# Both ends of a fused cross-attention and FFN kernel: rows moved from two queues, a PSUM bank for each row block, the last pass by chunks

## The chip, the cores and the metric

The kernel runs on one core of one Trainium2 chip. The metric is the device time of one execution in microseconds (us). PE is the matmul engine, DVE is VectorE, ACT is ScalarE, POOL is GpSimd, SP is the engine that here issues DMAs only. ACT can issue DMAs too; SP and ACT each have their own queue of them.

## The reference

x is (8, 256, 512), ctx is (8, 256, 512); 256 rows are 32 heads of 8 rows. All is float32.

```python
def xattn(k, v, q, ssm_kernel, D, head_dim):          # k = v = ctx, q = layernorm(x)
    kv = jnp.einsum('bhil,bhjl->bijhl', k_, v_)        # pairs (i, j) of the 8 rows of a head
    y = irfft(rfft(kv, 1024) * rfft(ssm_kernel, 1024))[..., :512]   # causal convolution along l
    out = y + kv * D
    return jnp.einsum('bijhl,bhil->bjhl', out, q_)     # sum over i
x = x + xattn(ctx, ctx, layernorm(x), ssm_kernel, D, 8)
gate, up = split(layernorm(x) @ w_gate_up.T)           # 512 -> 2 x 2048
x = x + (silu(gate) * up) @ w_down.T                   # 2048 -> 512
```

## The kernel before

**Tiling.** The rows are cut into 8 steps of 4 heads (32 rows of each of the 8 batches). A step is two row blocks (`bb` = 0, 1) of 128 rows: 4 batches by 32 rows, 512 columns. In `x`, `ctx` and `out` a block's 128 rows lie in 4 runs of 32 rows, and the kernel moves a block by 4 DMAs of 64 KB, one a batch.

**Attention, by head `g`.** The convolution is a product with Toeplitz matrices on PE. They are read with overlap (`load_toep`, `toeplitz`) from `kpad`, a DRAM scratch that the kernel first writes from `kp`, the reversed and padded `ssm_kernel` with D added at lag 0. POOL's `pair_products(g)` multiplies the row pairs of the transposed context `cT` into `kv[g % 2]` (two instructions: 1024 and 128 elements a partition). PE's `convolve(g, j)` makes output block j = 0 to 3 from j+1 products of 128x128 by 128x288 (10 a head, two PE instructions each) in PSUM bank `Y_BANK + j % 2`. ACT's `evac_y(g, j)` copies it to SBUF. DVE's `products(g)` multiplies it by the normalised query, and `reduce(g)` sums. From head 10 on (`few`), fewer products are used.

**Feed-forward, by pass.** 32 passes: 4 tiles of two steps by 8 groups of 256 inner columns. A pass has four runs of 12 matmuls `gate_up(p, c, up)` (L960; float32 split in a high and a low part, three products) for chunks c = 0, 1, and the next slot holds its `down(p, place)` (L981): four row blocks, each 2 chunks x 3 matmuls into bank `D_BANK + i % 2`, added to `acc` by DVE's `add_down`. Between them ACT takes silu and rounds (`round_a`), DVE multiplies (`multiply`), POOL makes the low part (`split_a`).

**Order.** Every engine runs one loop over slots s = 0 to 41, written out by hand. Slot s has head s (while s < 32) and pass s - 9. Slots 0 to 8 therefore hold attention alone; the first pass begins in slot 9. Transposes on PE share two PSUM banks (`T_BANK`) in one fixed order (`t_order`): each waits until the one two before it has been read out. Among them: context `c` (read by ACT `evac_c`), query `q`, attention output `o`, hidden rows `h` (ACT `round_h`, DVE `split_h`) and, in the first 8 passes, weights `w` (ACT `round_w`, DVE `split_w`). `hT` of a step must be split before the first `gate_up` of its tile.

**Start.** SP issues, in order: 8 DMAs of ctx step 0, the write of `kpad` once `kp` stands, the Toeplitz matrix of head 0 once `kpad` is written, 8 DMAs of x step 0, head 1's matrix, the differences, then 8 + 8 DMAs of step 1, 4 weight loads, head 2's matrix. PE runs 10 and 28 transposes of `ident` (`warm`) around the first context transposes.

**End.** In slot 41 PE has only `down(31, 0..3)`: block by block, both chunks of each; it waits for the low part of chunk 1 first. SP then stores steps 6 and 7 by 16 DMAs, each behind the `added` count of its block.

Of the kernel before, what the change touches and what calls it, by code (L numbers as in the profile page):

```python
# [5 lines left out]
P = 128  # L6
# [8 lines left out]
def xattn_ffn(nc, x, ctx, ssm_kernel, skip, w_gate_up, w_down, out):  # L15
# [70 lines left out]
    with ExitStack() as stack:  # L86
# [54 lines left out]
        x_loaded = [sem(f"x_loaded{i}") for i in range(BB)]  # L141
        toep_loaded = [sem(f"toep_loaded{i}") for i in range(2)]
# [81 lines left out]

# [24 lines left out]

        def context_of(s):

            n = s // STEP_HEADS + 1
            return n if s % STEP_HEADS == 2 and n < STEPS else None

        def averaged(s):


            n = s // STEP_HEADS + 1  # L260
            return n if n < STEPS and s % STEP_HEADS == (1 if n < ACC_STEPS else 2) else None
# [81 lines left out]
        def _(sp):  # L343
            def load_rows(n):
                for bb in range(BB):
                    if n > 0:
                        sp.wait_ge(t_ready, t_done("c", n - 1, bb))
                    for b in range(BLOCK_BATCHES):
                        sp.dma_start(batch_of(cnat[:, bb, :], b), batch_rows(ctx, n, bb, b)).then_inc(c_loaded[bb], 16)  # L349
# [3 lines left out]
            def load_x(n):  # L353
                if n >= ACC_STEPS:
                    sp.wait_ge(stored, ROW_INC * BB * (n - ACC_STEPS + 1))
                for bb in range(BB):
                    sp.wait_ge(x_loaded[bb], ROW_INC * n)
# [69 lines left out]
            for s in range(SLOTS + 1):  # L427
# [21 lines left out]
                for n in range(STEPS):  # L449
                    second = n % TILE_STEPS if end[n] < len(PASSES) - 1 else 0  # L450
                    if end[n] == p - 1 - second:
# [3 lines left out]
            sp.wait_ge(stored, ROW_INC * STEPS * BB)  # L455

        @block.gpsimd
        def _(pool):
# [10 lines left out]
            def pair_products(g):  # L469
                n, k = divmod(g, STEP_HEADS)  # L470
                if g > 1:
# [3 lines left out]
                if k == 0:  # L475
                    pool.wait_ge(c_evac, (n + 1) * BB)
                c = head_view(cT, k, CW)
                o = kv[g % 2][:, :].rearrange("p (a w) -> p a w", w=PAIRS)
                od = o[:, :, 0:DIAG * HD].rearrange("p a (d i) -> p a d i", i=HD)
                step_a = STEP_HEADS * CW  # L480
                nc.gpsimd.tensor_tensor(od, _pattern(c, [(step_a, JB), (0, DIAG), (1, HD)]),  # L481
                                        _pattern(c, [(step_a, JB), (1, DIAG), (1, HD)]), ALU.mult)
                nc.gpsimd.tensor_tensor(o[:, :, DIAG * HD:PAIRS], c[:, :, 0:DIAG], c[:, :, DIAG:2 * DIAG],
                                        ALU.mult).then_inc(kv_ready, 1)
# [22 lines left out]
            pair_products(0)  # L507
# [22 lines left out]
        def _(act):  # L530
            def evac_y(g, j):
                if few(g):
                    bank, done = (0, 0, 1, 0)[j], (1, 3, 5, 6)[j]
                else:
                    bank, done = j % 2, j + 1
# [3 lines left out]
                y = ps[:, Y_BANK + bank, 0:B * PAIRS].rearrange("p (b w) -> p b w", w=PAIRS)  # L539
# [83 lines left out]
            for s in range(SLOTS):  # L623
# [49 lines left out]
                if closing(s) is not None:  # L673
                    round_h(closing(s))
                if p is not None:
                    round_a(p, 1)
        @block.vector
        def _(dve):
# [35 lines left out]
            def query_deviation(n):  # L714
                for bb in range(BB):
                    dve.wait_ge(x_loaded[bb], ROW_INC * (n + 1))
# [61 lines left out]
            def add_down(p, place):  # L778
                q = None if p is None else block_at(p, place)
                if q is None:  # L780
# [4 lines left out]
                nc.vector.tensor_tensor(to, ps[:, D_BANK + i % 2, :], to, ALU.add).then_inc(added, 1)  # L785

            dve.wait_ge(kp_loaded, 32)
# [17 lines left out]
            for s in range(SLOTS + 1):  # L805
# [30 lines left out]
                if closing(s) is not None:  # L836
                    split_h(closing(s))
                if p is not None:
                    multiply(p, 1)
                if multiplied_in(s) is not None:  # L840
# [11 lines left out]
        def _(pe):  # L852
# [13 lines left out]
            def transpose_c(n):  # L866
                for bb in range(BB):
                    pe.wait_ge(c_loaded[bb], ROW_INC * (n + 1))
# [23 lines left out]
            def convolve(g, j):  # L892
                if j == 0:
                    pe.wait_ge(toep_loaded[g % 2], toep_count(g))
                    pe.wait_ge(kv_ready, g + 1)
                wait(pe, y_evac, y_at[g] + j - 1)
                for d in range(j + 1):
                    src = kv[g % 2][:, (j - d) * B * PAIRS:(j - d + 1) * B * PAIRS]
                    ins = nc.tensor.matmul(ps[:, Y_BANK + j % 2, 0:B * PAIRS],  # L899
# [93 lines left out]
            warm(10)  # L993
            transpose_c(0)
            warm(28)
            for s in range(SLOTS + 1):
                g, p, last = head_of(s), pass_of(s), pass_of(s - 1)

# [48 lines left out]
                if closing(s) is not None:  # L1047
                    transpose_h(closing(s))
                if p is not None:
                    gate_up(p, 1, 1)  # L1050
                down(last, 3)
# [28 lines left out]
```

## Time and profile before

| | |
|---|---|
| time, median of 3 runs | 747.94 us (747.74 to 748.52) |
| the profiled execution: its time | 747.16 us |
| its span, first to last instruction | 745.4 us |
| PE busy | 722.3 us (97%) |
| DVE, ACT, POOL busy | 409.1, 242.6, 237.3 us |
| mean granted TensorE clock | 1.000 |

The time holds 1.76 us beside the span. The page shows busy time of each engine; what sets the end in a stretch of the run is read from the waits there.

### The profile page before, as it was taken

The page shows a single profiled execution, that of the slowest core. Times are in us where ns is not written, and L with a number is a line of the kernel's source. Part 1 is how long each engine was busy: PE and PEld are TensorE (multiplying, and loading weights), DVE is VectorE, ACT ScalarE, POOL GpSimd, SP SyncE. Part 2 cuts the span into 40 slices and gives each one's busy share as a digit, 9 for nine tenths or more (in the row PEclk, how much of TensorE's full clock was granted, in tenths as well). Part 3 has the DMA queues.
Part 4 walks back from the last instruction along what each step waited for, and adds up shares of the span by engine and source line. Part 5 has one row for each costly group of instructions (what it writes and reads, how often), then busy time and mean ns, then how long its engine had stood idle before and what let it go on. Part 6 is the DMA issues. An engine that isn't in the chain of part 4 may idle for free.

```text
span 745.4 us, 9223 instructions
## 1 busy us (share of the span) xinstructions
PE 722.3 (97%) x3342; PEld 590.0 (79%) x3342; DVE 409.1 (55%) x517; ACT 242.6 (33%) x687; POOL 237.3 (32%) x198
## 2 busy tenths in 40 slices
PE   8996999999999999999999999999999999999996
PEld 7674788878888878888888888888888888888884
DVE  3879687675675644747455564756544532222222
ACT  3555544444344332333233232332332111111110
POOL 3424243422442424442344233532441111211210
PEclk9999999999999999999999999999999999999999
DMA  4342676675756956754555555645544455455522
GB/s 148 107 128 68 204 276 224 199 262 209 247 183 208 307 206 225 231 181 135 192 193 187 205 194 156 230 137 170 194 180 169 170 198 197 173 213 219 224 76 56
DMA packets 55053, 139.43 MB, mean 187 GB/s; under 512 B 7552, under 2 KB 27008, under 8 KB 46816
## 3 DMA queue, kind: packets, MB, share of 16 engines
q1 hardware_dynamic: 50304, 113.60, 45.4%
q10 hardware_dynamic: 4704, 25.23, 8.8%
q8 instruction: 27, 0.44, 0.2%
q14 instruction: 18, 0.15, 0.1%
HBM read 109.25 MB, written 29.56 MB: 186 GB/s over the span
## 4 chain that ended last, share of the span: by engine, by line
PE 87%; DVE 4%; issue 3%; SPq 2%; ACT 2%; DMA 1%; POOL 1%; POOLq 0%; DVEq 0%; ACTq 0%
PE ps L960 46%; PE ps L981 22%; PE ps L911 11%; PE ps L863 5%; PE ps L899 3%; DMA toep<-kpad 1%; DVE oT L712 1%; DVE xn L741 1%; DVE prod L690 0%; DVE prod L694 0%; SPq L422 0%; SPq L359 0%; SPq L349 0%; SPq L415 0%; DVE acc L785 0%
## 5 line engine op out<-in xcount | busy, mean ns | idle before, releaser
L960 PE MATMUL ps<-hT_hi,gu_hi 128*128 128x512 f32 x512 | 213.3, 417 | 0.0
L504 POOL TENSOR_TENSOR a_lo<-a_full,a_hi 128x512 fp32r<-128x512 f32 x64 | 82.8, 1293 | 373.8 <-ACT a_hi L602 373.8
L960 PE MATMUL ps<-hT_hi,gu_lo 128*128 128x512 f32 x512 | 200.5, 392 | 0.0
L960 PE MATMUL ps<-hT_lo,gu_hi 128*128 128x512 f32 x512 | 199.8, 390 | 0.0
L785 DVE TENSOR_TENSOR acc<-ps,acc 128x512 f32<-128x512 f32 x128 | 88.0, 688 | 102.9 <-PE ps L981 102.9
L776 DVE TENSOR_TENSOR a_full<-ps,a_full 128x512 f32<-128x512 f32 x64 | 44.2, 691 | 164.3 <-PE ps L960 164.3
L960 PEld LDWEIGHTS ps<-hT_hi,gu_lo 128*128 128x128 f32 x512 | 96.1, 188 | 20.8
L960 PEld LDWEIGHTS ps<-hT_lo,gu_hi 128*128 128x128 f32 x512 | 96.3, 188 | 20.4
L960 PEld LDWEIGHTS ps<-hT_hi,gu_hi 128*128 128x128 f32 x512 | 96.2, 188 | 20.4 <-DVE hT_lo L763 0.2
L981 PE MATMUL ps<-d_hi,a_hi 128*128 128x512 f32 x256 | 105.1, 411 | 1.4 <-POOL a_lo L504 1.4
L543 ACT ACTIVATE ysb<-ps 128x256 f32<-128x256 f32 x128 | 49.8, 389 | 158.0 <-PE ps L911 126.3
L981 PE MATMUL ps<-d_hi,a_lo 128*128 128x512 f32 x256 | 100.0, 390 | 0.0
L981 PE MATMUL ps<-d_lo,a_hi 128*128 128x512 f32 x256 | 99.6, 389 | 0.0
L602 ACT ACTIVATE a_hi<-a_full 128x512 fp32r<-128x512 f32 x64 | 40.7, 636 | 147.1 <-DVE a_full L776 147.1
L595 ACT ACTIVATE a_full<-ps 128x512 f32<-128x512 f32 x64 | 38.3, 598 | 144.5 <-PE ps L960 144.5
L481 POOL TENSOR_TENSOR kv<-cT 128x1024 f32<-128x1024 f32 x32 | 60.7, 1897 | 42.0 <-DVE prod L699 33.0
L712 DVE TENSOR_REDUCE oT<-prod 128x256 f32<-128x2048 f32 x32 | 72.9, 2278 | 0.2
L911 PE MATMUL ps<-kv,toep 128*128 128x288 f32 x220 | 67.7, 405 | 0.0
L690 DVE TENSOR_TENSOR prod<-ysb,qT 128x1024 f32<-128x1024 f32 x32 | 47.0, 1470 | 33.2 <-ACT ysb L545 33.2
L981 PEld LDWEIGHTS ps<-d_hi,a_hi 128*128 128x128 f32 x256 | 48.1, 188 | 11.9 <-POOL a_lo L504 1.8
L981 PEld LDWEIGHTS ps<-d_hi,a_lo 128*128 128x128 f32 x256 | 48.1, 188 | 10.2
L981 PEld LDWEIGHTS ps<-d_lo,a_hi 128*128 128x128 f32 x256 | 48.1, 188 | 10.0
(61 smaller groups left out, 754.6 us busy)
## 6 DMA issues: line engine op xcount, KB each, us to landing
gu_hi<-gu_parts SPq DMA_DIRECT2D x24, 1024.0 KB, 6.5
gu_lo<-gu_parts SPq DMA_DIRECT2D x24, 1024.0 KB, 8.9
d_hi<-d_parts SPq DMA_DIRECT2D x24, 512.0 KB, 3.5
d_lo<-d_parts SPq DMA_DIRECT2D x24, 512.0 KB, 4.5
wnat<-in_L_ffn_w_gate_up SPq DMA_DIRECT2D x32, 256.0 KB, 3.4
gu_parts<-gu_hi ACTq DMA_DIRECT2D x8, 1024.0 KB, 3.9
gu_parts<-gu_lo ACTq DMA_DIRECT2D x8, 1024.0 KB, 6.8
toep<-kpad SPq DMA_DIRECT2D x22, 192.0 KB, 2.9
```

Of the source, the lines that this page charges most:

```text
L481: nc.gpsimd.tensor_tensor(od, _pattern(c, [(step_a, JB), (0, DIAG), (1, HD)]), _pattern(c, [(step_a, JB), (1, DIAG), (1, HD)]), ALU.mult)
L504: nc.gpsimd.tensor_tensor(lo, a_full[:, c, 0:columns(p)], hi.bitcast(F32), ALU.subtract).then_inc(a_split, 1)
L543: nc.scalar.activation(od[:, :, :, 0:HD], yd, ACT.Copy)
L595: nc.scalar.activation(a_full[:, c, 0:columns(p)], ps[:, GATE_BANK, 0:columns(p)], ACT.Silu).then_inc(silu_done, 1)
L602: nc.scalar.activation(a_part[p % 2][0][:, c * TILE:c * TILE + columns(p)], a_full[:, c, 0:columns(p)], ACT.Copy).then_inc(a_hi, 1)
L690: nc.vector.tensor_tensor(_pattern(prod[:, :], [(sp, JB), (st, DIAG), (2, HD)]), _pattern(y, [(YW, JB), (QW, DIAG), (1, HD)]), _pattern(q, ...
L712: nc.vector.tensor_reduce(o, p, AX_XY, ALU.add).then_inc(reduced, 1)
L776: nc.vector.tensor_tensor(a, ps[:, UP_BANK, 0:columns(p)], a, ALU.mult).then_inc(product_done, 1)
L785: nc.vector.tensor_tensor(to, ps[:, D_BANK + i % 2, :], to, ALU.add).then_inc(added, 1)
L911: return nc.tensor.matmul(ps[:, Y_BANK + bank, 0:w], t_block, x_block, start=start, stop=stop, skip_group_check=True)
L960: ins = nc.tensor.matmul(ps[:, UP_BANK if up else GATE_BANK, 0:columns(p)], w_gu[w % 2][a][:, at:at + P], hT_cols(b, steps[0], 0, columns( ...
L981: ins = nc.tensor.matmul(ps[:, D_BANK + i % 2, :], a_part[p % 2][a][:, c * TILE + q * P:c * TILE + (q + 1) * P], w_d[w % 2][b][:, c * 512: ...
```

## The change

1. **Start.** `ssm_kernel` is loaded by SP instead of ACT. Block 0 of ctx step 0 stays with SP (4 DMAs), block 1 goes to ACT (4 DMAs), as does x step 0, now one DMA a block. The Toeplitz matrix of head 0 comes in two halves. ctx and x of step 1 are one DMA a block. The rest of SP's order stays.
2. **First pairs.** The pair products of head 0 are made by DVE instead of POOL, ahead of the query's statistics; POOL's products of head 1 wait for the normalised query. The statistics of query step 1 move from slot 1 to the start.
3. **Warm-up.** 8 and 6 float32 matmuls on a zeroed tile instead of 10 and 28 transposes; the first 8 no longer wait for `ident`.
4. **Banks.** Heads 0 to 9 convolve into four banks, `Y_BANK`, `Y_BANK + 1`, `D_BANK`, `D_BANK + 1`, one for each j; block j waits only for block j of the head before.
5. **Two late transposes.** `transpose_h` with its `round_h` and `split_h` in slots 12 and 16 goes behind `gate_up(p, 1, 1)`, `round_a(p, 1)` and `multiply(p, 1)`; in slots 20, 24, 28 and 32 it stays ahead.
6. **Last pass.** `down_last`: four banks, chunk 0 of all four blocks, then chunk 1 of all four.
7. **Last rows.** Step 6 is stored by one DMA a block; block 0 of steps 6 and 7 goes by SP, block 1 by ACT.

```diff
+        def y_bank(g, j):
+            return (Y_BANK, Y_BANK + 1, D_BANK, D_BANK + 1)[j]
+        def d_bank(p, i):
+            return D_BANK + (i % 2 if p < len(PASSES) - 1 else i - blocks_to[p])
+        def closing_behind(s):
+            return closing(s) if s - LAG < GROUPS else None
...
-            for bb in range(BB):
-                for b in range(BLOCK_BATCHES):
-                    sp.dma_start(batch_of(cnat[:, bb, :], b), batch_rows(ctx, 0, bb, b)).then_inc(c_loaded[bb], 16)
+            sp.dma_start(k_loaded, ssm_kernel).then_inc(kp_loaded, 16)
+            for b in range(BLOCK_BATCHES):
+                sp.dma_start(batch_of(cnat[:, 0, :], b), batch_rows(ctx, 0, 0, b)).then_inc(c_loaded[0], 16)
...
-            load_toep(0)
-            for bb in range(BB):
-                for b in range(BLOCK_BATCHES):
-                    sp.dma_start(batch_of(acc_of(0, bb), b), batch_rows(x, 0, bb, b)).then_inc(x_loaded[bb], 16)
+            sp.dma_start(toep[0][:, 2 * P:L], toeplitz(0, 2 * P, 2 * P)).then_inc(toep_near, 16)
+            sp.dma_start(toep[0][:, 0:2 * P], toeplitz(0, 0, 2 * P)).then_inc(toep_loaded[0], 16)
...
+            sp.wait_ge(added, blocks_to[-1] - 3)
+            sp.dma_start(block_rows(out, STEPS - 2, 0), acc_of(STEPS - 2, 0)).then_inc(stored, 16)
+            sp.wait_ge(added, blocks_to[-1] - 1)
+            for b in range(BLOCK_BATCHES):
+                sp.dma_start(batch_rows(out, STEPS - 1, 0, b), batch_of(acc_of(STEPS - 1, 0), b)).then_inc(stored, 16)
...
# POOL
+                if g == 1:
+                    pool.wait_ge(q_normed, BB)
-            pair_products(0)
...
# ACT
-            act.dma_start(k_loaded, ssm_kernel).then_inc(kp_loaded, 16)
             act.dma_start(dcol, skip.rearrange("(h o) -> h o", o=1)).then_inc(kp_loaded, 16)
+            for b in range(BLOCK_BATCHES):
+                act.dma_start(batch_of(cnat[:, 1, :], b), batch_rows(ctx, 0, 1, b)).then_inc(c_loaded[1], 16)
+            for bb in range(BB):
+                act.dma_start(acc_of(0, bb), block_rows(x, 0, bb)).then_inc(x_loaded[bb], 16)
...
+            act.wait_ge(added, blocks_to[-1] - 2)
+            act.dma_start(block_rows(out, STEPS - 2, 1), acc_of(STEPS - 2, 1)).then_inc(stored, 16)
+            act.wait_ge(added, blocks_to[-1])
+            for b in range(BLOCK_BATCHES):
+                act.dma_start(batch_rows(out, STEPS - 1, 1, b), batch_of(acc_of(STEPS - 1, 1), b)).then_inc(stored, 16)
...
# DVE
+            dve.wait_ge(c_evac, BB)
+            multiply_pairs(nc.vector, 0)
             query_deviation(0)
             normalise_query(0)
+            dve.wait_ge(q_normed, BB)
+            query_deviation(1)
...
# PE
-                wait(pe, y_evac, y_at[g] + j - 1)
+                wait(pe, y_evac, y_at[g] + j + 1 - LB)
...
-                    nc.tensor.transpose(ps[:, GATE_BANK, 0:P], ident[:, :], ident[:, :])
+                    nc.tensor.matmul(ps[:, GATE_BANK, 0:P], oT[:, 0:P], oT[:, 0:P], start=True, stop=True)
+            def down_last(p):
+                w, i = PASSES[p][0], blocks_to[p]
+                pe.wait_ge(d_loaded[w % 2], 32 * ((w - GROUPS) // 2 + 1))
+                pe.wait_ge(y_evac, y_at[H])
+                for c in range(CHUNKS):
+                    pe.wait_ge(a_split, CHUNKS * p + c + 1)
+                    for q in range(BB * TILE_STEPS):
+                        if c == 0 and q < 2:
+                            pe.wait_ge(added, i + q - 1)
+                        for n, (a, b) in enumerate(PARTS):
+                            ins = nc.tensor.matmul(
+                                ps[:, d_bank(p, i + q), :], a_part[p % 2][a][:, c * TILE + q * P:c * TILE + (q + 1) * P],
+                                w_d[w % 2][b][:, c * 512:(c + 1) * 512],
+                                start=c == 0 and n == 0, stop=c == CHUNKS - 1 and n == 2)
+                        if c == CHUNKS - 1:
+                            ins.then_inc(d_ready, 1)
...
-                if closing(s) is not None:
-                    transpose_h(closing(s))
+                if closing_ahead(s) is not None:
+                    transpose_h(closing_ahead(s))
                 if p is not None:
                     gate_up(p, 1, 1)
+                if closing_behind(s) is not None:
+                    transpose_h(closing_behind(s))
                 down(last, 3)
```

## Rows read from the trace of the kernel before

**Rows 1.** Windows: from:to, length, busy us of each engine (instructions), granted clock, DMA.

```profile
0.00:11.85 11.85, 9.25 (x47) 8.79 (x47) 2.60 (x7) 3.23 (x6) 3.56 (x12) 1.00 0.42 130
11.85:84.26 72.41, 62.05 (x290) 45.59 (x288) 58.51 (x79) 39.65 (x145) 25.29 (x23) 1.00 0.35 110
84.26:268.30 184.04, 181.15 (x908) 150.38 (x908) 125.62 (x159) 76.77 (x198) 64.78 (x52) 1.00 0.67 229
268.30:732.40 464.10, 464.10 (x2079) 380.83 (x2077) 218.88 (x270) 122.85 (x338) 142.36 (x111) 1.00 0.53 187
732.40:745.40 13.00, 5.76 (x25) 4.43 (x24) 3.46 (x5) 0.06 (x1) 1.26 (x1) 0.98 0.32 81
```

**Rows 2.** Waits of PE, whole span: total us, times, longest us.

```profile
PE ps L863 <- DVE d_lo L768: 2.9, 2, 1.5
...
PE ps L899 <- ACT ysb L545: 2.2, 4, 1.0
...
PE ps L981 <- POOL a_lo L504: 1.4, 1, 1.4
```

**Rows 3.** Timeline of SP's queue at the start: start us, us, instruction.

```profile
0.74 3.64 SPq L415 DMA_DIRECT2D cnat<-in_ctx  x8
...
6.62 3.68 SPq L422 DMA_DIRECT2D acc<-in_x  x8
```

**Rows 4.** DMA issues from 0 to 30 us: KB each, median us to landing.

```profile
cnat<-in_ctx SPq DMA_DIRECT2D x16, 64.0 KB, 2.0
toep<-kpad SPq DMA_DIRECT2D x4, 256.0 KB, 3.2
...
wnat<-in_L_ffn_w_gate_up SPq DMA_DIRECT2D x4, 256.0 KB, 3.7
...
kpad<-prod SPq DMA_DIRECT2D x1, 80.0 KB, 1.8
...
a_full<-in_L_xattn_D ACTq DMA_DIRECT2D x1, 0.1 KB, 2.2
```

**Rows 5.** Timeline of the start, engines: start us, us, instruction, idle before.

```profile
1.67 1.28 ACT L621 ACT_TABLE_LOAD   x1 [1.67 <-PEq L1069]
...
6.75 2.55 PE L990 MATMUL ps<-ident 128*128 128x128 f32 x11
...
7.95 1.89 POOL L481 TENSOR_TENSOR kv<-cT 128x1024 f32<-128x1024 f32 x1 [6.09 <-ACT cT L563]
...
10.59 1.42 PE L990 MATMUL ps<-ident 128*128 128x128 f32 x10
...
13.73 2.70 DVE L731 TENSOR_SCALAR xn<-acc,meanvar,rstd 128x512 f32<-128x512 f32 x2 [0.90 <-POOL rstd L498]
...
19.94 1.23 DVE L690 TENSOR_TENSOR prod<-ysb,qT 128x1024 f32<-128x1024 f32 x1 [3.52 <-ACT ysb L545]
```

**Rows 6.** Timeline of slot 5: statistics and normalisation of one step, on DVE.

```profile
50.71 1.27 DVE L753 BATCH_NORM_STATS2 stats<-acc 128x6 f32<-128x512 f32 x2
...
53.21 1.00 DVE L741 TENSOR_SCALAR xn<-acc,meanvar,rstd 128x512 f32<-128x512 f32 x2 [0.80 <-POOL rstd L498]
```

**Rows 7.** Timeline of PE: head 2's ten products, and the first pass's first matmul.

```profile
25.34 5.20 PE L899 MATMUL ps<-kv,toep 128*128 128x288 f32 x20 [0.84 <-DMA toep<-kpad]
...
84.26 0.50 PE L960 MATMUL ps<-hT_hi,gu_hi 128*128 128x512 f32 x1
```

**Rows 8.** Timeline of slot 16: the hidden rows of step 3.

```profile
262.47 1.22 PE L863 MATMUL ps<-ident,xn 128*128 128x128 f32 x8 [1.44 <-DVE d_lo L768]
...
263.77 1.29 DVE L763 TENSOR_TENSOR hT_lo<-ps,hT_hi 128x512 fp32r<-128x512 f32 x2 [0.85 <-ACT hT_hi L579]
```

**Rows 9.** Timeline of the end.

```profile
733.86 0.50 PE L981 MATMUL ps<-d_hi,a_hi 128*128 128x512 f32 x1 [1.43 <-POOL a_lo L504]
...
736.27 7.41 SPq L411 DMA_DIRECT2D out<-acc  x16
...
739.63 0.69 DVE L785 TENSOR_TENSOR acc<-ps,acc 128x512 f32<-128x512 f32 x1 [0.67 <-PE ps L981]
```

More of the change, by code:

```diff
@@ L141, in xattn_ffn @@
         x_loaded = [sem(f"x_loaded{i}") for i in range(BB)]
+        toep_near = sem("toep_near")
+        nothing = sem("nothing")
         toep_loaded = [sem(f"toep_loaded{i}") for i in range(2)]
@@ L193, in batch_rows, with block_rows, c_count, x_count @@
             return dram[bb * BLOCK_BATCHES + b, n * STEP_ROWS:(n + 1) * STEP_ROWS, :]
+        def block_rows(dram, n, bb):
+            return dram[bb * BLOCK_BATCHES:(bb + 1) * BLOCK_BATCHES, n * STEP_ROWS:(n + 1) * STEP_ROWS, :]
+        def c_count(n):
+            return sum(16 if m == 1 else ROW_INC for m in range(n + 1))
+        def x_count(n):
+            return sum(16 if m <= 1 else ROW_INC for m in range(n + 1))
         def batch_of(block, b):
@@ L250, in closing, with closing_ahead @@
             return post_of(s) if s >= LAG else None
+        def closing_behind(s):
+            return closing(s) if s - LAG < GROUPS else None
+        def closing_ahead(s):
+            return closing(s) if s - LAG >= GROUPS else None
         def context_of(s):
@@ L260, in averaged @@
             n = s // STEP_HEADS + 1
-            return n if n < STEPS and s % STEP_HEADS == (1 if n < ACC_STEPS else 2) else None
+            return n if 1 < n < STEPS and s % STEP_HEADS == (1 if n < ACC_STEPS else 2) else None
         def few(g):
@@ L347, in load_rows @@
                         sp.wait_ge(t_ready, t_done("c", n - 1, bb))
+                    if n == 1:
+                        sp.dma_start(cnat[:, bb, :], block_rows(ctx, n, bb)).then_inc(c_loaded[bb], 16)
+                        continue
                     for b in range(BLOCK_BATCHES):
@@ L449, in _ @@
                 for n in range(STEPS):
-                    second = n % TILE_STEPS if end[n] < len(PASSES) - 1 else 0
-                    if end[n] == p - 1 - second:
+                    second = n % TILE_STEPS
+                    if end[n] == p - 1 - second and end[n] < len(PASSES) - 1:
                         store_step(n)
@@ L532, in evac_y @@
                 if few(g):
-                    bank, done = (0, 0, 1, 0)[j], (1, 3, 5, 6)[j]
+                    bank, done = Y_BANK + (0, 0, 1, 0)[j], (1, 3, 5, 6)[j]
                 else:
-                    bank, done = j % 2, j + 1
+                    bank, done = y_bank(g, j), j + 1
                 act.wait_ge(y_ready, y_at[g] + done)
@@ L784, in add_down @@
                 to = acc_of(PASSES[p][1][q // BB], q % BB)
-                nc.vector.tensor_tensor(to, ps[:, D_BANK + i % 2, :], to, ALU.add).then_inc(added, 1)
+                nc.vector.tensor_tensor(to, ps[:, d_bank(p, i), :], to, ALU.add).then_inc(added, 1)
+            nc.vector.memset(oT[:, 0:P], 0.0).then_inc(nothing, 1)
             dve.wait_ge(kp_loaded, 32)
@@ L989, in warm @@
                 for _ in range(count):
-                    nc.tensor.transpose(ps[:, GATE_BANK, 0:P], ident[:, :], ident[:, :])
+                    nc.tensor.matmul(ps[:, GATE_BANK, 0:P], oT[:, 0:P], oT[:, 0:P], start=True, stop=True)
[15 more added lines that the diff above has]
+                            ins.then_inc(d_ready, 1)
+            pe.wait_ge(nothing, 1)
+            warm(8)
             pe.wait_ge(ident_ready, 4)
-            warm(10)
             transpose_c(0)
-            warm(28)
+            warm(6)
             for s in range(SLOTS + 1):
                 g, p, last = head_of(s), pass_of(s), pass_of(s - 1)
+                if s == SLOTS:
+                    down_last(last)
+                    continue
                 late = last is None
```

50 lines of the change are left out of this document (31 added, 19 removed).

## The prediction

> **What bounds the kernel now.** I read the windows first [rows 1]. Cut at the first convolution, at the first pass, at the first pass of the second tile and at the last pass, they show five stretches with different limits. From 268.3 to 732.4 us PE is busy for all of 464.1: nothing off PE can gain there, and the change touches no matmul in it. From 84.3 to 268.3 PE idles for only 2.9 us, and the waits [rows 2] name it: two waits of PE on `d_lo`. Before 84.26 PE is busy 62.05 of 72.41 us and VectorE 58.51, so neither is the bound alone; a chain through both is. The first 11.85 us and the last 13.0 hold almost no useful PE work. So what can be had lies in three places: before the first pass, at two transposes, and behind the last pass.
>
> The queue of SP [rows 3] gives the limit at both ends: one issue every 0.46 us (3.64 us for 8, 3.68 for 8), whatever the DMA carries. The last store is issued at 736.27 + 15 x 0.463 = 743.2 [rows 9] and the span ends 2.2 us later, at 745.4; PE was done at 739.6.
>
> **Start: part by part.**
> *ctx and the kernel row.* SP now issues the kernel row and four DMAs, the fourth at 0.74 + 4 x 0.46 = 2.58; ACT issues `dcol` and four, also to 2.58. With 2.0 us to landing [rows 4] both blocks are there at 4.6; before, the second block's last was issued at 3.96 and landed near 5.96. POOL started when both were transposed and copied, at 7.95 [rows 5], 2.0 after that landing. The two blocks now come together, so the second queues behind the first for one copy, about 1.0: `cT` is ready at 7.6. ACT's two x issues and its table load of 1.28 [rows 5] end at 3.96 + 1.28 = 5.2, ahead of the first copy; if the blocks landed sooner, this would be late next.
> *Pairs on VectorE.* 1024 products take VectorE 1.23 [rows 5]; the 128 others are bounded by zero and a second 1.23, and I take 0.25, by size. So `kv` of head 0 stands at K = 9.0. On POOL it began at 7.95 with 1.89 for the large part alone. Bounds for K: 8.3 (nothing queues) and 10.3 (ctx lands as late as before).
> *Toeplitz halves.* `dcol` lands at 2.94 (2.2 [rows 4]), two small VectorE steps bring 3.6, `kpad` 1.8 more, and the near half at most 3.2 after 5.45, hence 8.7: ahead of K, at no cost. Cover gone, the excess would only delay three output blocks that wait for the query anyway.
> *x by ACT.* Block DMAs of 256 KB, issued at 3.04 and 3.50; the nearest row is the 256 KB weight load with 3.7, so they land by 7.2, ahead of K. Cover gone, the statistics start late by the excess.
> *Query.* Statistics to normalised rows took 50.71 to 54.21 in slot 5, 3.5 us [rows 6]; at the start they ended at 13.73 + 2.70 = 16.43 [rows 5], the last instruction stretched from 1.00 to 2.70 while POOL made the pairs of head 1. POOL now waits for the normalised rows, so I take 3.5: ready at 12.5, a gain of 3.9. Queued behind POOL's wait are only the pairs of head 1; at 1.89 + 0.45 they end at 14.9, just when PE has finished head 0. The first products on VectorE move with it, from 19.94 to 16.0. VectorE's second statistics (1.7 us) fall into the gap before them: no cost, cover 1.8 us.
> *Step 1 as four issues, not sixteen.* Twelve issues less take 5.5 us out of SP's queue ahead of the matrix of head 2, for which PE waits 0.84 [rows 7]. Its pairs would have stood about 0.5 before it (19.94 + 2.5 of products + 2.35 on POOL = 24.8 against 25.34), so 0.5 is gained.
> *Four banks.* The `ysb` waits are 2.2 us in 4 [rows 2]. With a bank for each j, block j waits for a copy made a whole head earlier, so they go. One of 0.3 lies in head 1, where PE then waits for head 2's pairs; I take 1.9, between zero (VectorE is late instead) and 2.2. Heads 8 and 9 use the down banks too, but `down` of the first pass comes a slot later and behind copies already made.
> *Warm-up.* PE work moved to idle PE, ahead of K: nothing.
> Sum of the start: 3.9 + 0.5 + 1.9 = 6.3 us, so the first pass begins near 78.0 instead of 84.26. Bounds: 2.6 (K at 10.3 and no gain at the banks or the matrix: 3.9 - 1.3) and 8.0 (K at 8.3, and 1.0 of the statistics' 1.7 out of slot 1).
>
> **Two late transposes.** In slots 12 and 16 the hidden transposes find both banks held until VectorE has split the weights. Behind `gate_up(p, 1, 1)`, 12 matmuls later, the split is long done: 1.45 each. In slot 12 nothing needs the rows soon. In slot 16 the next slot does: before, transposes began at 262.47 and the split ended at 263.77 + 1.29 = 265.06 [rows 8], 2.6 later. Now they begin near 263.8, and ACT and VectorE first do `round_a` and `multiply`, one block of 512 each, 0.69 by the nearest row of that size [rows 9], so the split ends at 263.8 + 2.6 + 0.7 to 1.4 = 267.1 to 267.8. PE has a transpose pair (1.0), 6 down matmuls (0.24 each: 24 from 733.86 to 739.63) and one convolution product (0.5) until then, so stands at 266.7 and waits 0.4 to 1.1. The first `gate_up` starts near 267.5 instead of 268.3: 0.8 gained. Together 2.2; bounds 1.45 (all given back) and 2.9.
>
> **End.** PE idles 1.43 ahead of the last down for the low part of chunk 1 [rows 9]; chunk 0 of four blocks (12 matmuls, 2.8 us) now covers it. The second block waits for the add of the pass before, about 0.2. So the last add ends 1.3 earlier, at 740.32 - 1.3 = 739.0. ACT then issues four stores, the last at 739.05 + 3 x 0.46 = 740.4, and with 2.2 behind it the end is 742.65: 2.75 gained. Five issues on each queue replace 16 on one. The upper bound is 2.9. The bytes: 81 GB/s at a share of 0.32 [rows 1] make some 250 GB/s at full share, so 1.05 MB take 4.2 us from the first add at 736.8: with 2.2 behind, 743.2, still 2.2 gained. Below nothing: chunk by chunk, the first add ends at 736.8, not 736.2; if the stores flowed no faster than before, the end would be 0.6 later.
>
> One page speaks against the two queues. The Trainium skill, DMA: Bandwidth & Descriptors, section Issuing engines are not separate DMA queues, says that DMAs of all issuing engines share the same 16 DMA engines, so that a second issuer only saves issue time, usually small beside the transfer. By it the parts on the queues would bring little, and the time would be that of rival B. The trace disagrees here on the size: 16 issues take 7.41 us and the whole window uses a 0.32 share.
>
> **The sum.** 6.3 + 2.2 + 2.75 = 11.25. Span 745.4 - 11.25 = 734.15; with 1.76 around it 735.9; the profiled execution lay 0.78 below the median of the runs (747.16 against 747.94): 736.7.
>
> **The rivals.**
> *B, the transfers set the pace, not the issue.* For it: ctx, x, `kpad` and the matrix now all fall into 2 to 9 us. Against it: DMA shares of 0.42 before 11.85 and 0.32 at the end [rows 1]. Then K is 10.3 (start 5.0) and the stores lose 0.6: 5.0 + 2.2 - 0.6 = 6.6, time 741.3.
> *C, VectorE takes over.* For it: 58.51 of 72.41 busy; the 1.9 of the banks and 0.5 of the matrix return as waits for VectorE, and slot 17 takes back all of one late transpose. Against it: the `ysb` waits are shorter than VectorE's idle 13.9. Then 3.9 + 1.45 + 2.75 = 8.1, time 739.8.
> *D, slower: the convolutions run at half pace.* The warm-up transposes stood 0.23 us apart at first (11 in 2.55) and 0.14 apart from 10.6 us on (10 in 1.42) [rows 5], though the granted clock reads 1.00, the level of 2.4 GHz, over the whole stretch [rows 1]. The warm-up is cut, and the head loop has idle places. A head's ten products cost 5.2 us [rows 7], so each head at half pace costs 5.2, and from 2.2 heads on all is lost; with four heads 736.7 + 20.8 = 757.5. Against it: PE went on at its pace behind idle times of 1.4 to 1.5 us [rows 2, 8].
> *E, nothing moves,* because the start's gain is waited for again ahead of the first pass and the end ones are transfers: 748.
>
> **Chances.** Forecast 0.64, B 0.12, C 0.18, D 0.03, E 0.03. The forecast's own range is 734.0 to 738.5; with C and the bounds the range is 734.0 to 740.5, leaving B, D, E out (0.18). About 0.2% (1.5 us) is what a measurement can tell from no change: faster is forecast, B and C, 0.94; the same 0.03; slower 0.03.
>
> **What would show it.** First convolution near 9.0, `xn` ready near 12.5, first products near 16.0, first pass near 78; no `ysb` waits of PE; no `d_lo` waits, but one of 0.4 to 1.1 on `hT_lo` near 256; no `a_lo` wait of PE, and 3.6 us from the last add to the span's end instead of 5.1. The prediction is wrong if ctx lands after 5.5, if PE waits for VectorE more than before in slots 1 to 8, or if the stores take over 4 us from the last add.

## The result, and the profile after

The changed kernel takes 754.93 us (median of 4 runs, 754.02 to 755.68); the kernel before took 748.15 beside it (747.74 to 748.52). The ratio is 1.009, 95% interval 1.0073 to 1.0108: slower, by 6.8 us, where 736.7 was forecast. The profiled execution took 754.02 with a span of 752.2, so 1.8 lie around the span, as before.

Windows of the changed kernel, cut as in [rows 1] (first convolution, first pass, near the first pass of the second tile, and near the end of PE's work; the last two cuts do not fall on the same instruction in both kernels):

```profile
0.00:12.08 12.08, 6.05 (x36) 5.70 (x36) 4.17 (x10) 3.01 (x6) 1.26 (x10) 0.97 0.44 136
12.08:90.73 78.65, 65.97 (x289) 50.59 (x289) 57.17 (x79) 39.77 (x145) 24.17 (x23) 0.90 0.35 100
90.73:273.50 182.77, 182.27 (x915) 151.57 (x915) 126.41 (x159) 77.03 (x201) 67.96 (x54) 1.00 0.68 233
273.50:738.00 464.50, 464.40 (x2080) 381.12 (x2079) 218.42 (x271) 122.22 (x335) 139.91 (x109) 1.00 0.54 186
```

The first pass starts at 90.73, 6.47 later than before and 12.8 later than forecast (84.26 - 6.3). From there to the end of the last add it is 651.89 us (90.73 to 742.62), where 656.06 were needed before: the middle gained 4.2. From the last add to the span's end it is 9.6, where it was 5.1. So the gain of the middle is there, and both ends lost: 6.47 - 4.17 + 4.5 = 6.8, the whole difference of the spans. The second window holds more idle PE (12.68 against 10.36), and a granted clock of 0.90, at which the same matmuls keep PE busy for 65.97 us instead of 62.05.

Timeline of the start, changed kernel (start us, us, engine or queue, instruction, idle before and its releaser), to be read against [rows 3] and [rows 5]:

```profile
3.10 1.74 ACTq L667 DMA_DIRECT2D acc<-in_x  x2
...
7.92 1.22 DVE L253 TENSOR_TENSOR kv<-cT 128x1024 f32<-128x1024 f32 x1 [3.22 <-ACT cT L609]
8.71 0.34 SPq L465 DMA_DIRECT2D toep<-kpad  x1
...
9.27 0.69 DVE L774 BATCH_NORM_STATS2 stats<-acc 128x6 f32<-128x512 f32 x1
...
11.88 0.69 DVE L774 BATCH_NORM_STATS2 stats<-acc 128x6 f32<-128x512 f32 x1 [1.93 <-DMA acc<-in_x]
11.88 1.11 SPq L400 DMA_DIRECT2D acc<-in_x  x2
12.08 6.12 PE L968 MATMUL ps<-kv,toep 128*128 128x288 f32 x12 [4.54 <-DMA toep<-kpad]
...
23.16 0.69 DVE L774 BATCH_NORM_STATS2 stats<-acc 128x6 f32<-128x512 f32 x1 [8.26 <-DMA acc<-in_x]
...
25.69 0.69 DVE L774 BATCH_NORM_STATS2 stats<-acc 128x6 f32<-128x512 f32 x1 [1.84 <-DMA acc<-in_x]
...
26.82 1.23 DVE L747 TENSOR_TENSOR prod<-ysb,qT 128x1024 f32<-128x1024 f32 x1
...
29.39 1.89 POOL L253 TENSOR_TENSOR kv<-cT 128x1024 f32<-128x1024 f32 x1 [12.11 <-DVE prod L756]
...
31.24 0.45 POOL L255 TENSOR_TENSOR kv<-cT 128x128 f32<-128x128 f32 x1
...
31.79 6.74 PE L968 MATMUL ps<-kv,toep 128*128 128x288 f32 x20 [5.92 <-issue]
```

`cT` and the pairs came as forecast (pairs from 7.92, `kv` at 9.3). But x step 0, issued at 3.1, holds VectorE until 11.88, and x step 1, issued at 11.88, until 23.16 and 25.69. VectorE stands at its queue's head for it, with the products of head 0 behind: they start at 26.82, 6.9 later than before. The pairs of head 2 wait on POOL for those products, and PE idles 5.92 until they are made (its row names no releaser, but it starts right behind them, at 31.79).

DMA from 0 to 10 us, changed kernel: busy share in slices of 0.25 us (tenths), what was moved, and issues with KB each and the time to landing, to be read against [rows 4]:

```profile
DMA  0000000849997788638411222122222222222235
GB/s 0 0 0 0 0 0 0 156 132 263 230 205 246 271 320 213 172 139 184 119 8 41 100 92 68 55 98 98 106 115 98 100 92 98 98 98 106 106 127 193
...
kpad<-prod SPq DMA_DIRECT2D x1, 80.0 KB, 5.2
```

Once the 64 KB DMAs of ctx are done, from 5.5 us to the issue of the matrix at 8.71, only the two x DMAs and the write of `kpad` are under way. Window over that stretch (the last two numbers are the DMA share and GB/s):

```profile
5.50:8.50 3.00, 2.04 (x19) 1.85 (x17) 0.58 (x1) 2.38 (x6) 0.00 (x0) 1.00 0.25 94
```

The queues are not empty, yet three quarters of the DMA engines' time is idle. The `kpad` write, queued among them, takes 5.2 us instead of 1.8, and the Toeplitz matrix follows it.

Timeline of the end, changed kernel, to be read against [rows 9]:

```profile
739.89 2.73 DVE L842 TENSOR_TENSOR acc<-ps,acc 128x512 f32<-128x512 f32 x4 [3.13 <-PE ps L1072]
740.61 0.62 SPq L502 DMA_DIRECT2D out<-acc  x1
741.29 0.62 ACTq L729 DMA_DIRECT2D out<-acc  x1
741.97 5.22 SPq L505 DMA_DIRECT2D out<-acc  x4
742.65 4.91 ACTq L732 DMA_DIRECT2D out<-acc  x4
```

Four stores of 64 KB behind one block-wide store need 5.22 us to issue, where sixteen took 7.41: the block store holds up even the issuing.

### The profile page after: what moved, and what is told of

Same layout as the page of the kernel before. It is cut to its first block, busy times and chain, and to the rows that moved or that the text cites. A ratio compares the mean times of both kernels' runs of the same rounds, so it can differ in the third digit from the quotient of the medians.

```text
span 752.2 us, 9184 instructions
## 1 busy us (share of the span) xinstructions
PE 722.6 (96%) x3332; PEld 591.8 (79%) x3332; DVE 408.9 (54%) x520; ACT 242.0 (32%) x687; POOL 233.3 (31%) x196
## 4 chain that ended last, share of the span: by engine, by line
PE 90%; DVE 4%; DMA 2%; issue 1%; ACT 1%; POOL 0%; DVEq 0%; ACTq 0%; POOLq 0%
PE ps L1029 47%; PE ps L1050 22%; PE ps L980 11%; PE ps L929 6%; PE ps L968 4%; DMA toep<-kpad 1%; DVE oT L769 1%; DMA kpad<-prod 1%; DVE prod L747 1%; DVE prod L751 0%; DVE acc L842 0%; PE ps L1072 0%; DMA a_full<-in_L_xattn_ssm_kernel 0%; POOL kv L253 0%; DVE prod L756 0%
## 5 line engine op out<-in xcount | busy, mean ns | idle before, releaser
L1050 PE MATMUL ps<-d_hi,a_hi 128*128 128x512 f32 x248 | 102.1, 412 | 0.0
L1050 PE MATMUL ps<-d_hi,a_lo 128*128 128x512 f32 x248 | 96.9, 391 | 0.0
L1050 PE MATMUL ps<-d_lo,a_hi 128*128 128x512 f32 x248 | 96.5, 389 | 0.0
L253 POOL TENSOR_TENSOR kv<-cT 128x1024 f32<-128x1024 f32 x31 | 58.8, 1896 | 44.9 <-DVE prod L756 40.3
L980 PE MATMUL ps<-kv,toep 128*128 128x288 f32 x220 | 67.8, 405 | 0.0
L968 PE MATMUL ps<-kv,toep 128*128 128x288 f32 x200 | 55.6, 437 | 10.5 <-issue 5.9
L968 PEld LDWEIGHTS ps<-kv,toep 128*128 128x128 f32 x200 | 40.3, 207 | 22.1 <-issue 6.3
```

Of the source, the lines that this page charges most:

```text
L253: eng.tensor_tensor(od, _pattern(c, [(step_a, JB), (0, DIAG), (1, HD)]), _pattern(c, [(step_a, JB), (1, DIAG), (1, HD)]), ALU.mult)
L968: ins = nc.tensor.matmul(ps[:, y_bank(g, j), 0:B * PAIRS], toep[g % 2][:, (LB - 1 - d) * P:(LB - d) * P], src, start=d == 0, stop=d == j)
L980: return nc.tensor.matmul(ps[:, Y_BANK + bank, 0:w], t_block, x_block, start=start, stop=stop, skip_group_check=True)
L1050: ins = nc.tensor.matmul(ps[:, D_BANK + i % 2, :], a_part[p % 2][a][:, c * TILE + q * P:c * TILE + (q + 1) * P], w_d[w % 2][b][:, c * 512: ...
```

## The experiments

Theory F: a block-wide DMA, whose DRAM side is 4 batches of 32 rows, runs on few of the 16 DMA engines; what queues behind it there waits. The rivals: S, the early statistics of query step 1 put a late transfer at the head of VectorE's queue; B1, any DMA of 256 KB is too big; T, too many bytes are under way at once from two queues, however they are cut; and the parts of the prediction. The kernel before was timed on each of the three chips that were used (748.13, 748.36 and 747.9). A time without an interval is that of one execution.

**All block-wide DMAs as four of 64 KB, on the same queues.** The same for ctx and x of step 1 and for the stores.

```diff
-                act.dma_start(acc_of(0, bb), block_rows(x, 0, bb)).then_inc(x_loaded[bb], 16)
+                for b in range(BLOCK_BATCHES):
+                    act.dma_start(batch_of(acc_of(0, bb), b), batch_rows(x, 0, bb, b)).then_inc(x_loaded[bb], 16)
...
```

> Every block-wide row DMA is again four DMAs of 32 rows, each on the queue that the change gave it (x step 0 by eight issues of ACT); nothing else differs from the changed kernel. Theory F (a block-wide DMA keeps only a few of the 16 DMA engines busy: share 0.22 at 98 GB/s in the changed kernel, and what is queued on those engines waits): the kpad write lands within 2.5 us of its issue instead of 5.2, the rows of x step 1 within 3 us instead of 10 to 12, the stretch from the last add to the span's end is 3.6 to 4.2 us instead of 9.6, and the time is 738 to 745 us although ACT now issues until 6.7 us. Theory T (too many bytes at once from two queues, however they are cut): kpad still takes over 4 us, the end stays over 7 us, the time is 749 us or more.

740.16 us. `kpad` lands after 2.1, x by ACT after 2.3, the last add is 4.1 ahead of the end, the first pass starts at 82.37. F holds and T falls: the loss is gone with the shape, though the same bytes move from the same queues in four times the issues. What is late next is ACT: its eight x issues last until 6.92, its copies of `cT` begin at 8.36, and the first convolution waits for `kv` until 11.57.

**Each block-wide DMA as two of two batches.**

```diff
+            at = bb * BLOCK_BATCHES + 2 * h
+            return dram[at:at + 2, n * STEP_ROWS:(n + 1) * STEP_ROWS, :]
...
```

> Every block-wide row DMA of the changed kernel is cut into two DMAs of two batches each (64 rows). Theory F, with the number of engines following the outermost count of the DRAM side (4 batches before, 2 now): half the engines again, share near 0.11 at 50 GB/s where only such rows move, x step 0 lands some 5 us later than in the changed kernel, the end stretches by 4 us or more, and the time is 762 us or more. Theory T: the same bytes in smaller pieces, so the same or a little better than the changed kernel: 750 to 756 us.

773.57 us. Half the size and twice the number made it worse by 18.6 than the changed kernel, so size alone (B1) does not explain it. DMA of this kernel from 18 to 28 us, in slices and as one window:

```profile
GB/s 49 49 57 57 49 49 49 49 49 49 49 49 57 57 49 49 49 49 49 49 49 49 66 49 49 49 49 49 49 49 66 49 49 49 49 49 49 49 49 66
...
18.00:28.00 10.00, 2.60 (x10) 2.44 (x11) 2.08 (x6) 1.45 (x3) 2.83 (x3) 0.55 0.13 51
```

With two batches the rate is 49 GB/s, half of the 98 with four. Its timeline there:

```profile
16.54 11.46 SPq L406 DMA_DIRECT2D acc<-in_x  x4
...
22.78 0.69 DVE L783 BATCH_NORM_STATS2 stats<-acc 128x6 f32<-128x512 f32 x1 [9.50 <-DMA acc<-in_x]
```

Four issues need 11.46 us. The rate follows the outermost count of the pattern, 2 or 4, at some 25 GB/s for each. The Trainium skill, DMA: Bandwidth & Descriptors, section Why a DMA increments its semaphore by 16 and not by 1, says that a DMA is spread over the largest number of engines, up to 16, that divides the outermost dimension of both its patterns. The trace agrees: 4 of 16 is 0.25 and 2 of 16 is 0.125, beside measured shares of 0.25 and 0.13.

**Statistics of step 1 back in slot 1**, block-wide DMAs kept.

```diff
-            return n if 1 < n < STEPS and s % STEP_HEADS == (1 if n < ACC_STEPS else 2) else None
+            return n if n < STEPS and s % STEP_HEADS == (1 if n < ACC_STEPS else 2) else None
...
-            dve.wait_ge(q_normed, BB)
-            query_deviation(1)
```

> The changed kernel with the statistics of query step 1 back in slot 1; block-wide DMAs stay. VectorE waits 8.3 and 1.8 us for x step 1 ahead of its first products in the changed kernel. If that wait sets the first pass (theory S): first products at 22 to 23 us instead of 26.8, first pass 3 to 5 us earlier, time 749 to 752 us. If the late matrix of head 0 and head 2 sets it alone (theory F without S): first pass within 1 us of the changed kernel's 90.7, time 753 to 755 us. The end is not touched: 9.6 us from the last add.

752.86 us, between what S and F alone gave. The first products come at 19.30 instead of 26.82, but the first pass only 1.15 earlier, at 89.58, where S gave 3 to 5. Waits of PE before the first pass (total us, times, longest):

```profile
PE ps L965 <- DMA toep<-kpad: 9.9, 2, 6.8
```

The matrix of head 2 is behind the same transfers, and PE waits for it instead. The end stays at 9.5. S names a true wait, but the wait was the visible part of a slow queue: with it gone the next one sets the time.

**All rows by 64 KB DMAs, x step 0 shared by the queues** (block 0 by SP between the `kpad` write and the wait for it, block 1 by ACT), statistics back in slot 1.

```diff
             sp.dma_start(kpad[:, 0:KROW], kp[:, 0:KROW]).then_inc(kpad_written, 16)
+            for b in range(BLOCK_BATCHES):
+                sp.dma_start(batch_of(acc_of(0, 0), b), batch_rows(x, 0, 0, b)).then_inc(x_loaded[0], 16)
             sp.wait_ge(kpad_written, 16)
...
```

> All rows by DMAs of 32 rows; x step 0 is split, block 0 by SP right behind the kpad write, block 1 by ACT behind its half of ctx; statistics of query step 1 back in slot 1; the rest as in the changed kernel. Theory F: the prediction's sum comes true but for details: K near 9, first pass at 78 to 80 us, end 3.6 to 4.2 us, time 736 to 740 us. Theory T: kpad over 4 us, the start no better than before, time 744 us or more.

737.21 us (736.39 to 737.51); the ratio to before is 0.985, interval 0.9829 to 0.987. This version beats both kernels. Its timeline:

```profile
10.11 3.18 PE L963 MATMUL ps<-kv,toep 128*128 128x288 f32 x12 [1.98 <-DMA toep<-kpad]
...
16.96 1.23 DVE L745 TENSOR_TENSOR prod<-ysb,qT 128x1024 f32<-128x1024 f32 x1 [3.96 <-ACT ysb L588]
...
79.44 0.50 PE L1024 MATMUL ps<-hT_hi,gu_hi 128*128 128x512 f32 x1
...
728.61 2.73 DVE L840 TENSOR_TENSOR acc<-ps,acc 128x512 f32<-128x512 f32 x4 [3.13 <-PE ps L1067]
...
731.12 1.82 SPq L502 DMA_DIRECT2D out<-acc  x4
731.83 1.87 ACTq L730 DMA_DIRECT2D out<-acc  x4
```

The first pass starts at 79.44, 4.8 earlier than before, and the end comes 4.1 after the last add, with the four last stores of a queue issued in 1.82 and 1.87.

**Block-wide DMAs on 128 rows that lie in a row.** The size and number of the DMAs of the changed kernel are kept. This kernel computes on other rows (128 consecutive ones of one batch) and stores step 6 in a scratch, not in `out`.

```diff
-            return dram[bb * BLOCK_BATCHES:(bb + 1) * BLOCK_BATCHES, n * STEP_ROWS:(n + 1) * STEP_ROWS, :]
+            return dram[bb * BLOCK_BATCHES + n, 0:P, :]
...
```

> The changed kernel with each block-wide row DMA reading 128 consecutive rows of one batch instead of 4 runs of 32 rows (so the kernel computes on other rows of ctx and x there), and the two block stores of step 6 writing to a scratch tensor, so step 6 does not reach the output. Number, size, queue and place of the DMAs are those of the changed kernel. Theory F in its sharper form (the count of the outermost dimension, 4, sets how many engines a DMA gets): with 128 outermost all engines share, x step 1 lands within 5 us, first pass at 76 to 80 us, 3.4 to 4.4 us from the last add to the end, time 732 to 738 us. Theory B1 (one DMA of 256 KB is slow or blocks its queue by its size): as the changed kernel, 750 us or more.

736.03 us (735.67 to 736.13), ratio 0.9835 (0.9818 to 0.9851). The outermost count of the pattern went from 4 to 128, and 18.9 us went with it. The rows of a DMA then also lie in one run in DRAM; that this alone helps is unlikely, as the DMAs over 2 batches have fewer breaks than those over 4 and ran at half their rate. DMA issues from 0 to 30 us (KB each, us to landing):

```profile
acc<-in_x ACTq DMA_DIRECT2D x2, 256.0 KB, 3.9
...
acc<-in_x SPq DMA_DIRECT2D x2, 256.0 KB, 5.4
```

Here x by ACT lands after 3.9, close to the 3.7 that the prediction had taken, and the early statistics cost nothing that shows: the first pass starts at 78.89. F holds, B1 falls, and S is only a consequence.

The other seven kernels are edits of the version of 737.21 us, which their expectations call e4. They ran on other chips than it did, so they are read by stages of the profiles. Three of them (transposes ahead, last pass block by block, one queue at the end) have its start unchanged, which shows how firm a difference there is. Timeline of two of these, head 0's convolution, first with the transposes ahead, then with one queue at the end:

```profile
10.09 3.18 PE L963 MATMUL ps<-kv,toep 128*128 128x288 f32 x12 [1.62 <-DMA toep<-kpad]
```

```profile
9.82 4.81 PE L953 MATMUL ps<-kv,toep 128*128 128x288 f32 x12 [1.98 <-DVE kv L255]
```

The same twelve instructions take 3.18 and 4.81 us. The first pass starts at 79.44, 79.54 and 79.15 in the three kernels of the shorter time and at 80.95 in that of the longer. So a start is compared below with one of the same pace.

**Late transposes back ahead of `gate_up(p, 1, 1)`.**

```diff
-            return closing(s) if s - LAG < GROUPS else None
+            return None
...
-            return closing(s) if s - LAG >= GROUPS else None
+            return closing(s)
```

> The e4 kernel with the hidden transposes of slots 12 and 16 ahead of the last gate_up again. The prediction's term: 2.2 us slower than e4 (at most 2.9), with two waits of PE for d_lo of 1.45 us back. Rival: VectorE is the bound around these slots, so within 0.7 us of e4.

740.06 us, ratio 0.9893 (0.9874 to 0.9912). From the first pass to the last add 654.66, against 651.90: the transposes are worth 2.76, and the two waits on `d_lo` are back:

```profile
PE ps L924 <- DVE d_lo L823: 2.9, 2, 1.5
```

**Two banks for the convolutions.**

```diff
-            return (Y_BANK, Y_BANK + 1, D_BANK, D_BANK + 1)[j]
+            return Y_BANK + j % 2
...
-                wait(pe, y_evac, y_at[g] + j + 1 - LB)
+                wait(pe, y_evac, y_at[g] + j - 1)
```

> The e4 kernel with two PSUM banks for the convolutions of heads 0 to 9 as in the kernel before. The prediction's term: 1.9 us slower than e4, with waits of PE for ysb of 1.5 to 2.5 us back. Rival C: VectorE takes the time back, 0.7 us or less.

739.45 us, ratio 0.9883 (0.9863 to 0.9902). The first pass starts at 81.01, 1.5 to 1.9 later than in the three of the same pace. The waits of PE show why:

```profile
PE ps L963 <- ACT ysb L588: 2.0, 4, 0.8
```

**Statistics early again, on 64 KB DMAs.**

```diff
+            dve.wait_ge(q_normed, BB)
+            query_deviation(1)
```

> The e4 kernel with the statistics of query step 1 at the start, as in the changed kernel. x step 1 is then issued from 11.5 to 15.2 us and lands near 17.1, after the normalised rows of step 0. Theory S (VectorE stands at its head for x step 1): first products begin 0.8 to 1.5 us later than e4's 16.96 and the time is 0.5 to 1.5 us above e4's. Rival: the 1.7 us taken out of slot 1 win, time 0.5 to 1.5 us below.

738.32 us, ratio 0.9869 (0.9849 to 0.9889). The first products and the first pass (80.63) come 1.2 later, the size expected, but not by the expected cause. Timeline:

```profile
9.62 4.87 PE L966 MATMUL ps<-kv,toep 128*128 128x288 f32 x12 [2.08 <-DMA toep<-kpad]
...
18.16 1.23 DVE L745 TENSOR_TENSOR prod<-ysb,qT 128x1024 f32<-128x1024 f32 x1 [0.65 <-ACT ysb L588]
```

The products wait for `ysb`, that is for PE, not for x; head 0's convolution took 4.87. Beside the kernel of that pace (80.95) it is 0.3 earlier. No cost of the early statistics shows once the rows land in time.

**Last pass block by block.**

```diff
-            return D_BANK + (i % 2 if p < len(PASSES) - 1 else i - blocks_to[p])
+            return D_BANK + i % 2
...
-                if s == SLOTS:
-                    down_last(last)
-                    continue
```

> The e4 kernel with the last pass block by block as before (two banks), the stores still from two queues. The prediction's term: 1.3 us slower than e4, with one wait of PE for a_lo of 1.4 us back. Rival: the stores set the end, not the adds, so within 0.5 us of e4.

737.79 us, ratio 0.9869 (0.9853 to 0.9884). First pass to last add takes 653.23, 1.33 more, and PE's wait on `a_lo` (1.4) is back. But the stores end 3.6 after the last add instead of 4.1: some of the gain goes back there, and 0.9 is left.

**All last stores on SP.**

```diff
-            sp.wait_ge(added, blocks_to[-1] - 3)
...
+            for n in (STEPS - 2, STEPS - 1):
+                store_step(n)
...
```

> The e4 kernel with all 16 stores of steps 6 and 7 on SP's queue, the last pass still by chunks. The prediction (issue sets the pace, 0.46 us each): 16 issues from the first add, some 7.4 us, then 2.2 us; 3.0 to 3.5 us slower than e4. The rival by the page on DMAs (a second issuer saves only issue time that is small beside the transfer): 0.7 us or less.

740.04 us, ratio 0.9891 (0.9875 to 0.9908); the profiled execution took 741.74. The span ends 7.05 after the last add, against 4.06. Timeline of its end:

```profile
730.12 2.73 DVE L830 TENSOR_TENSOR acc<-ps,acc 128x512 f32<-128x512 f32 x4 [3.15 <-PE ps L1057]
730.84 7.39 SPq L449 DMA_DIRECT2D out<-acc  x16
```

The issue of 64 KB stores is the limit on one queue, 0.46 each, and the second queue is worth 3.0 us. The rule of the Trainium skill that the prediction weighed (DMA: Bandwidth & Descriptors, section Issuing engines are not separate DMA queues) expects little of a second issuer, as it saves issue time alone. It is issue time that is saved here, but for these 64 KB stores the trace disagrees on the size, by those 3.0.

**Pairs of head 0 on POOL.**

```diff
+            pair_products(0)
             pool.wait_ge(consts_ready, 1)
...
-            dve.wait_ge(c_evac, BB)
-            multiply_pairs(nc.vector, 0)
```

> The e4 kernel with the pair products of head 0 on POOL again. By the prediction's working (1.5 us on VectorE against 2.35 on POOL, statistics of the query free of it): the matrix of head 0 comes last in e4 (a wait of 2.0 us of PE), so the pairs are off the path on either engine; but on VectorE they stand ahead of the query's statistics, so moving them to POOL lets the statistics start when x lands. Between 1.0 us faster than e4 (statistics first) and 0.8 us slower (pairs last). Theory F says nothing here.

739.13 us, ratio 0.9881 (0.9866 to 0.9896). The first pass starts at 81.70, outside what was expected. Timeline:

```profile
10.61 4.84 PE L962 MATMUL ps<-kv,toep 128*128 128x288 f32 x12 [2.90 <-POOL kv L255]
```

The start of that pace gave 80.95, so 0.75 remain for VectorE's pairs, as much as the first convolution is later (10.61 against 9.82).

**The old warm-up.**

```diff
-                    nc.tensor.matmul(ps[:, GATE_BANK, 0:P], oT[:, 0:P], oT[:, 0:P], start=True, stop=True)
+                    nc.tensor.transpose(ps[:, GATE_BANK, 0:P], ident[:, :], ident[:, :])
...
-            pe.wait_ge(nothing, 1)
-            warm(8)
             pe.wait_ge(ident_ready, 4)
+            warm(10)
             transpose_c(0)
-            warm(6)
+            warm(28)
```

> The e4 kernel with the warm-up of the kernel before: 10 and 28 transposes of the identity, behind the identity. The prediction's term is nothing (within 0.5 us) as long as the 28 end before the matrix of head 0 comes at 10.1 us; they took 5.3 us before and would now run from 6.7 to 12.0, so up to 1.9 us of delay of the first convolution is the other bound, most of it hidden behind the query's rows at 13.1. Rival D (the pace of PE in the first heads hangs on the kind of warm-up): convolutions of heads 0 and 1 at 0.92 us a product, 2 us slower or more.

738.24 us, ratio 0.987 (0.9855 to 0.9884). The 28 transposes last until 11.2, so the first convolution starts at 11.18, in full pace (3.08). The first pass starts at 80.27, 0.7 to 1.1 later than in the three of that pace.

## Why the prediction was wrong

The sign was wrong through one price. The step that failed is *x by ACT*: "Block DMAs of 256 KB, issued at 3.04 and 3.50; the nearest row is the 256 KB weight load with 3.7, so they land by 7.2". A row of the same size was taken for a DMA of another shape. Block 0 was there by 9.27, when VectorE came to it, and block 1 held VectorE until 11.88. With 128 rows in a row the same size lands after 3.9: the price was right for that shape only. The premise on the queue, "one issue every 0.46 us (3.64 us for 8, 3.68 for 8), whatever the DMA carries", went with it: behind a block-wide store four issues took 5.22 us. The same DMAs stand in three more terms of the sum.

- *Second statistics.* "VectorE's second statistics (1.7 us) fall into the gap before them: no cost, cover 1.8 us" rested on x step 1 landing early. Its first block landed 11 us after its issue, and VectorE waited 8.26 and 1.84. With 64 KB DMAs no cost shows, so the cover was there.
- *Step 1 as four issues, not sixteen.* Instead of gaining 0.5, the four slowed what came behind them on SP's queue: the four weight loads took 4.71 us to issue, where they took 1.84 before, and landed after 11.1 us (3.7 in [rows 4]), and the matrix of head 2 landed after 7.8 (3.2). Fewer issues bought nothing even where they are quick: from the first products to the convolution of head 2 it is 4.98 us with four issues (128 rows in a row) and with sixteen (the version of 737.21), against 5.40 before, so the 0.4 had there does not come from them.

```profile
13.03 4.71 SPq L430 DMA_DIRECT2D wnat<-in_L_ffn_w_gate_up  x4
...
wnat<-in_L_ffn_w_gate_up SPq DMA_DIRECT2D x4, 256.0 KB, 11.1
```

- *End.* Forecast 3.6 from the last add, measured 9.6. With 64 KB stores it is 4.1, and with rows in a row 3.5.

From the forecast span (734.15) to the measured one it is 18.05: 12.8 at the start, 5.95 at the end (9.58 against 3.63), and the middle 0.67 better (651.89, where 656.06 - 2.2 - 1.3 = 652.56 was forecast). No rival had this price: slower was given 0.03, all of it to D, and B, which named the transfers, priced them by the flow of the kernel before, whose rows all went in 64 KB DMAs, and came to 741.3.

What held, each measured with that price out of the way:

- The late transposes: 2.76, forecast 2.2. Of the give-back in slot 16 one wait of 0.50 on `hT_lo` shows, where 0.4 to 1.1 were forecast. The forecast's "instead of 268.3" is the edge of a window; the first `gate_up` of the second tile stood at 267.93, so its own 267.5 gives 0.4 in slot 16 and not 0.8. First the kernel before, then the changed one:

```profile
267.93 0.61 PE L960 MATMUL ps<-hT_hi,gu_hi 128*128 128x512 f32 x1
...
271.64 0.50 PE L1029 MATMUL ps<-hT_hi,gu_hi 128*128 128x512 f32 x1 [0.50 <-DVE hT_lo L820]
```

- Four banks: 1.5 to 1.9, forecast 1.9, and the `ysb` waits are gone. Of rival C's return of them as waits for VectorE only 0.3 shows: PE's wait on `gu_lo` is 1.7 with four banks, and 1.4 with two.
- Chunked last pass: 1.33 to the last add, forecast 1.3. Second queue at the end: 3.0.
- Pairs on VectorE: `kv` at 9.3 in the changed kernel (forecast 9.0); on POOL they cost 0.75. The warm-up was put at nothing and is worth 0.7 to 1.1, since the old one would last until 11.2, past the matrix at 10.1.
- The start as a whole: 4.8 in the version of 737.21, forecast 6.3. The near half of the matrix, forecast "at most 3.2" after 5.45, was there at 10.1, 4.1 after its issue, ahead of which `kpad` took 2.4 instead of 1.8: 64 KB DMAs of x and ctx move at the same time. That is rival B at the start, which had 5.0 there. At the end, where B had a loss of 0.6, this version gains 2.3: 1.33 by the chunks, and 4.1 instead of 5.1 behind the last add.

Rival D, convolutions at half pace, was of the right sign and is not the cause: the kernel with 128 rows in a row has the same convolutions and warm-up and takes 736.03. A part of it is there as a consequence: behind idle PE of 4.54 and 5.92 us heads 0 and 2 took 6.12 and 6.74 us in the changed kernel, where 3.15 to 3.18 and 5.09 to 5.20 are had at a granted clock of 1.00. That is 4.6 us of PE time; how much of it the first pass sees is not shown.

How much of the 12.8 at the start is VectorE's wait, and how much the matrices, is not split: with the early statistics gone, the matrix of head 2 sets the time, and the reverse was not run.

## What to carry to other kernels

Price a DMA by a row of its own shape, and look at the outermost count of the DRAM pattern before the bytes: 4 DMAs merged into one of 4 by 32 rows ran at 98 GB/s, and without that shape the kernel was 15 to 19 us faster (740.16 and 736.03), while one of 128 rows cost nothing that shows. A low DMA share with work in the queue is the sign of it in a profile, and moving the waiting instruction only shows the next wait. When several edits come together, measure the good ones apart: here the others gained 10.9 us (748.13 to 737.21) once that shape was undone.

## What the runs showed of the hardware

- The slow DMAs stall the issue too: 4 issues of 64 KB took 5.22 us behind a DMA over 4 batches, and 4 issues over 2 batches took 11.46, where 64 KB ones take 0.46 each.
- PE's pace after a pause varied with no edit at the start. Head 0's twelve products took 3.18 us after 1.98 us of idle PE in the version of 737.21 and 4.81 after 1.98 in the kernel with one queue at the end. Windows over those twelve, in that order (the number after the engines is the granted clock):

```profile
10.10:13.30 3.20, 3.19 (x14) 2.51 (x15) 1.97 (x6) 1.39 (x6) 0.93 (x2) 1.00 0.67 211
```

```profile
9.82:14.63 4.81, 4.81 (x14) 3.44 (x15) 2.44 (x7) 1.39 (x6) 2.07 (x2) 0.65 0.61 189
```

- Windows of the changed kernel read 1.00 (20 to 25 us) and 0.50 (30 to 35 us), the levels of 2.4 and 1.2 GHz; a mean of 0.65 is a stretch partly at either. It costs 1.6 us of the start. Which executions it meets stays open: the idle time ahead of it is the same in both, and the old warm-up, with no idle PE there, had 1.00.
- The clock also fell at head 7, in all twelve kernels with four banks and in neither with two. Transposes of ctx and convolution of head 7, and a window over the latter, first in the version of 737.21, then with two banks:

```profile
52.47 1.22 PE L924 MATMUL ps<-ident,cnat 128*128 128x128 f32 x8 [1.74 <-DVE gu_lo L823]
...
56.96 6.88 PE L963 MATMUL ps<-kv,toep 128*128 128x288 f32 x20
...
56.96:63.84 6.88, 6.88 (x22) 4.94 (x22) 6.67 (x8) 2.68 (x10) 2.85 (x3) 0.73 0.00 0
```

```profile
54.04 1.23 PE L924 MATMUL ps<-ident,cnat 128*128 128x128 f32 x8 [1.36 <-DVE gu_lo L823]
...
58.02 5.10 PE L963 MATMUL ps<-kv,toep 128*128 128x288 f32 x20
...
58.02:63.12 5.10, 5.10 (x22) 3.53 (x20) 5.03 (x8) 2.61 (x11) 1.80 (x2) 1.00 0.02 3
```

- PE idles 1.74 us ahead of these transposes with four banks and 1.36 with two, and 1.5 behind them in both. Head 7's twenty products take 5.50 to 7.06 us in the twelve kernels and 5.10 in the two. That the longer pause is the reason is not shown. The next transposes come 11.22 us after those of ctx with four banks and 10.67 with two, so some 0.5 us of it shows. A small part of rival D's loss is thus there in every version with four banks, and the 1.5 to 1.9 of the banks are what is left with it.
